# Sparse experts in a hybrid stack: tokens scattered to a region per expert in DRAM, and 23 blocks of 512 rows

## What was changed

The shared network still works on all tokens by chunks. The normalised tokens are turned to rows, and each row, with its gate and its destination beside it, is written twice by indirect DMA from GpSimd, into the region that its two experts have in DRAM; the place comes from a count of the tokens chosen before it. Then 23 blocks of 512 rows are worked off, a fixed number that covers every distribution; which expert a block has and where its rows begin is read from a table computed on the chip. A block loads its expert's split weights (128 x 2053 float32) and its rows, turns them to features by four transposes, runs one network, turns the result back by four transposes, scales it by the gate, and writes it by four indirect DMAs to two slots per token. At the end the two slots are loaded, turned, summed and added to X. The split weights are made once, during the shared chunks of the first stage, and kept in DRAM. The regions are cleared by DMA in the Mamba stage.

```diff
--- before.py
+++ after.py
...
+SUB = CH // P
+BLOCK = 512
+BT = BLOCK // P
+NBLOCK = (2 * TOK + N_EXP * (BLOCK - 1)) // BLOCK
+ROW = D + 2
+GATE, DEST = D, D + 1
+XS_ROWS = N_EXP * TOK + BLOCK
+SPILL = NBLOCK * BLOCK
+YS_ROWS = SPILL + 2 * TOK
+W_ROW = 4 * FF + NF + 1
+W1_HI, W1_LO, W2_HI, W2_LO, B1, B2 = 0, FF, 2 * FF, 3 * FF, 4 * FF, 4 * FF + NF
...
+def ffn_dram(nc):
+    xs = [nc.dram_tensor(f"moe_rows{i}", (XS_ROWS, ROW), F32, kind="Internal").ap() for i in range(2)]
+    ys = nc.dram_tensor("moe_out", (YS_ROWS, D), F32, kind="Internal").ap()
+    weights = nc.dram_tensor("moe_weights", (N_FFN, P, W_ROW), F32, kind="Internal").ap()
+    return {"xs": xs, "ys": ys, "weights": weights}
...
+def clear_rows(sp, X, dram, cleared):
+    n = XS_ROWS // P * ROW
+    width = n // 52
+    for i in range(2):
+        src = X[:, TOK:TOK + width].unsqueeze(1).to_broadcast([P, 52, width])
+        dst = dram["xs"][i].rearrange("(p r) m -> p (r m)", p=P).rearrange("p (k m) -> p k m", m=width)
+        sp.dma_start(dst, src).then_inc(cleared[i], 16)
...
-def ffn_setup(nc, ctx, name, w, raw, loaded):
...
+def ffn_phase(nc, name, X, K, w, dram, call, raw=None, loaded=None):
+    make = raw is not None
+    xs, ys, weights = dram["xs"][call], dram["ys"], dram["weights"]
+    cut, ntab = table_slices()
+    NROW, NBUF, NIN, NY = 4, 3, 4, 3
     with ExitStack() as ctx:
         ph = Phase(nc, ctx, name)
...
+            sp.wait_ge(s["table"], 2)
+            for j in range(NBLOCK):
+                i = j % NBUF
+                e = sp.value_load(which_i[0:1, j:j + 1], min_val=1, max_val=N_EXP)
+                if j >= NBUF:
+                    sp.wait_ge(s["flat"], j - NBUF + 1)
+                sp.dma_start(wbuf[i][:].bitcast(F32), weights[bass.ds(e, 1), :, :].rearrange("e p m -> (e p) m")).then_inc(w_in[i], 16)
+                if j == 0:
+                    for r in range(NROW):
+                        sp.wait_ge(scattered[r], 16 * 2 * SUB * (NCH // NROW))
+                r0 = sp.value_load(where_i[0:1, j:j + 1], min_val=0, max_val=N_EXP * TOK)
+                if j >= NIN:
+                    sp.wait_ge(s["turned"], j - NIN + 1)
+                    sp.wait_ge(s["dest"], j - NIN + 1)
+                    sp.wait_ge(s["evicted"], j - NIN + 1)
+                sp.dma_start(rin[j % NIN][:].rearrange("p j m -> p (j m)"),
+                             xs[bass.ds(r0, BLOCK), :].rearrange("(p j) m -> p (j m)", p=P)).then_inc(rin_in[j % NIN], 16)
+            for i in range(NY):
+                sp.wait_ge(sent[i], 16 * BT * len(range(i, NBLOCK, NY)))
+            for c in range(NCH):
+                i = c % NROW
+                if c >= NROW:
+                    sp.wait_ge(s["merged"], c - NROW + 1)
+                src = ys[SPILL:, :].rearrange("(k c p j) m -> c p k (j m)", k=2, c=NCH, p=P)[c]
+                sp.dma_start(back_in[i][:].rearrange("p k j m -> p k (j m)"), src).then_inc(back_loaded[i], 16)
...
+            def turn_in(c):
+                after(pe, s["rows0"], c)
                 for u in range(SUB):
+                    m = pe.transpose(bank_x[:, u * P:(u + 1) * P], X[:, c * CH + u * P:c * CH + (u + 1) * P], K["ident"][:])
+                m.then_inc(s["xt"], 1)
+            def turn_back(c):
+                pe.wait_ge(s["rows0"], c + 1)
+                after(pe, s["xn_hi"], c)
+                after(pe, s["xn_lo"], c)
+                for u in range(SUB):
+                    m = pe.transpose(bank_back[:, u * P:(u + 1) * P], rows[c % NROW][:, 0, u, 0:D], K["ident"][:])
+                m.then_inc(s["back"], 1)
...
+            def rank(c):
+                pe.wait_ge(s["chosen"], c + 1)
+                pe.wait_ge(s["carry"], c + 1)
+                out = bank_l[:, 0:SUB * N_EXP].rearrange("p (u e) -> p u e", u=SUB)
+                pe.matmul(out, before_r[:], chosen[:], start=True, stop=False)
+                for d in range(1, SUB):
+                    pe.matmul(out[:, d:, :], ones_r[:], chosen[:, 0:SUB - d, :], start=False, stop=False)
+                pe.matmul(out, ones_r[:], carry[c % 2][:].unsqueeze(1).to_broadcast([P, SUB, N_EXP]), start=False, stop=True).then_inc(s["ranked"], 1)
...
+            def shared_down(c):
+                after(pe, s["added"], c)
+                for f in range(NF):
+                    pe.wait_ge(s["h_lo"], c * NF + f + 1)
+                    t = slice(f * P, (f + 1) * P)
+                    m = split_matmul(pe, bank_down[:], shared[:, W2_HI:][:, t], shared[:, W2_LO:][:, t], h_hi[c % 2][:, f, :], h_lo[c % 2][:, f, :],
+                                     f == 0, f == NF - 1)
+                m.then_inc(s["down"], 1)
+            pe.wait_ge(s["const"], 64)
+            for i in range(-2, NCH):
+                if i + 2 < NCH:
+                    turn_in(i + 2)
+                if i >= 0:
+                    if i == 0:
+                        pe.wait_ge(s["w_lo"], 2) if make else pe.wait_ge(s["shared_in"], 16)
+                    pe.wait_ge(s["xn_lo"], i + 1)
+                    up(i, shared, xn_hi[i % 2][:], xn_lo[i % 2][:], 0)
+                if 0 <= i + 1 < NCH:
+                    turn_back(i + 1)
+                if i >= 0:
+                    up(i, shared, xn_hi[i % 2][:], xn_lo[i % 2][:], 1)
+                if 0 <= i + 1 < NCH:
+                    route(i + 1)
+                if i >= 0:
+                    shared_down(i)
+                if 0 <= i + 1 < NCH:
+                    rank(i + 1)
+            pe.wait_ge(s["prod"], NCH)
+            pe.wait_ge(s["carry"], NCH + 1)
+            pe.matmul(bank_l[:, 0:N_EXP], ones_r[:], carry[NCH % 2][:], start=True, stop=True).then_inc(s["total"], 1)
...
+            def turn(j):
+                pe.wait_ge(rin_in[j % NIN], 16 * (j // NIN + 1))
+                if j == 0:
+                    pe.wait_ge(s["rows0"], NCH)
+                if j == 1:
+                    pe.wait_ge(s["over"], 1)
+                after(pe, s["xg_lo"], j - 1)
+                for u in range(BT):
+                    m = pe.transpose(bank_t[j % 2][:, u * P:(u + 1) * P], rin[j % NIN][:, u, 0:D], K["ident"][:])
+                m.then_inc(s["turned"], 1)
+            def block_up(j):
+                pe.wait_ge(w_in[j % NBUF], 16 * (j // NBUF + 1))
+                pe.wait_ge(s["xg_lo"], j + 1)
+                for half in range(2):
+                    up(NCH + j, wbuf[j % NBUF], xn_hi[j % 2][:], xn_lo[j % 2][:], half)
+            def block_down(j):
+                n, i = NCH + j, j % NBUF
+                if j == 0:
+                    pe.wait_ge(s["added"], NCH)
+                after(pe, s["flat"], j)
+                for f in range(NF):
+                    pe.wait_ge(s["h_lo"], n * NF + f + 1)
+                    t = slice(f * P, (f + 1) * P)
+                    m = split_matmul(pe, bank_o[0][:], wbuf[i][:, W2_HI:][:, t], wbuf[i][:, W2_LO:][:, t], h_hi[n % 2][:, f, :], h_lo[n % 2][:, f, :],
+                                     f == 0, f == NF - 1)
+                m.then_inc(s["down"], 1)
+            def turn_out(j):
+                pe.wait_ge(s["flat"], j + 1)
+                after(pe, s["evicted"], j)
+                for u in range(BT):
+                    m = pe.transpose(bank_o[1][:, u * D:(u + 1) * D], flat[j % 2][:, u * P:(u + 1) * P], K["ident"][:])
+                m.then_inc(s["turned_out"], 1)
+            for j in range(-2, NBLOCK):
+                if j + 2 < NBLOCK:
+                    turn(j + 2)
+                if 0 <= j + 1 < NBLOCK:
+                    block_up(j + 1)
+                if j >= 1:
+                    turn_out(j - 1)
+                if j >= 0:
+                    block_down(j)
+            turn_out(NBLOCK - 1)
+            for c in range(NCH):
+                pe.wait_ge(back_loaded[c % NROW], 16 * (c // NROW + 1))
+                if c < NF:
+                    pe.wait_ge(s["gelu_hi"], (NCH + NBLOCK - 1) * NF + c + 1)
+                after(pe, s["joined"], c - NF + 1)
                 for u in range(SUB):
+                    out = bank_h[c % NF][:].rearrange("p (t j) -> p j t", j=SUB)[:, u, :]
+                    for k in range(2):
+                        m = pe.matmul(out, back_in[c % NROW][:, k, u, :], K["ident"][:], start=k == 0, stop=k == 1)
+                m.then_inc(s["merged"], 1)
...
+            def hidden(n, bias, f):
+                act.wait_ge(s["up"], n * NF + f + 1)
+                after(act, s["h_lo"], (n - 1) * NF + f + 1)
+                act.activation(h[:, f, :], bank_h[f][:], ACT.Gelu_apprx_tanh, bias=bias[:, f:f + 1])
+                after(act, s["down"], n - 1)
+                act.activation(h_hi[n % 2][:, f, :], bank_h[f][:], ACT.Gelu_apprx_tanh, bias=bias[:, f:f + 1]).then_inc(s["gelu_hi"], 1)
+            def normalise(c):
+                act.wait_ge(s["shift"], c + 1)
+                r = rows[c % NROW]
+                if c >= NROW:
+                    act.wait_ge(scattered[c % NROW], 16 * 2 * SUB * (c // NROW))
+                for u in range(SUB):
```

(196 more changed lines are left out.)

459 lines of the change are left out of this document (189 added, 270 removed).

## The computation

```python
x = x + mamba(_layernorm(x))
x = x + _L0_ffn_ref(_layernorm(x))
x = x + attn_b(_layernorm(x))
x = x + _L0_ffn_ref(_layernorm(x))
x = x + attn_a(_layernorm(x))
x = x + ternary_ffn(_layernorm(x))
x = x + lru(_layernorm(x))
x = x + ternary_ffn(_layernorm(x))

def _ffn(x, w1, b1, w2, b2):
    h = jax.nn.gelu(x @ w1.T + b1)          # 128 -> 512
    return h @ w2.T + b2                    # 512 -> 128
logits = xf @ router_w.T + router_b         # 8 experts
routing = jax.nn.softmax(logits, axis=-1)
sel_w, sel_idx = jax.lax.top_k(routing, 2)
sel_w = sel_w / sel_w.sum(axis=-1, keepdims=True)
comb = jnp.zeros_like(routing).at[jnp.arange(U)[:, None], sel_idx].set(sel_w)
# every expert's output on every token, times comb (0 for six of eight), summed
out = _ffn(xf, *shared) + sum(comb[:, e, None] * _ffn(xf, *spec[e]) for e in range(8))
```

## The kernel as it stood

| | |
|---|---|
| time, median of 3 runs | 3875.34 us (3867.78 to 3878.15) |
| profiled execution | 3869.72 us, span 3867.8 us |
| TensorE (PE) busy | 3268.4 us, 85% of the span |
| VectorE (DVE) busy | 2357.2 us, 61% |
| ScalarE (ACT) busy | 2079.8 us, 54% |
| GpSimd (POOL) busy | 1005.2 us, 26% |
| moved by DMA | 105.94 MB, mean 27 GB/s; 0 to 2 GB/s in slices 2 to 13 of 40 equal ones, which hold the Mamba and the first expert stage but for their ends |

### Profiler output for the unedited kernel

How to read it: one execution, slowest core, us unless ns; L and a number is a source line. 1 busy time by engine, 2 the same in 40 slices (tenths; PEclk the granted TensorE clock), 3 DMA queues, 4 the chain that set the end, 5 groups by cost and what they waited for, 6 DMA issues and landing times. The chain is left out here.

```text
span 3867.8 us, 50258 instructions
## 1 busy us (share of the span) xinstructions
PE 3268.4 (85%) x13984; PEld 1815.3 (47%) x13984; DVE 2357.2 (61%) x3377; ACT 2079.8 (54%) x3411; POOL 1005.2 (26%) x973
## 2 busy tenths in 40 slices
PE   5777877779999885799999849999974999995897
PEld 2333333347777533455555327777732222222444
DVE  4999999845555543576767365555665122334676
ACT  2323323257777610255555527777732999992434
POOL 2444444313333311011111103333322000001313
PEclk8888888879999877799999959999976999997898
DMA  2000000000000022312221120000011111112000
GB/s 83 0 1 0 0 0 0 0 2 1 0 0 0 20 66 89 80 39 50 55 47 42 29 85 1 0 0 0 0 48 66 38 42 44 44 34 54 7 0 27
DMA packets 44949, 105.94 MB, mean 27 GB/s; under 512 B 8998, under 2 KB 11607, under 8 KB 43975
## 3 DMA queue, kind: packets, MB, share of 16 engines
q1 hardware_dynamic: 44870, 105.00, 9.9%
HBM read 67.43 MB, written 33.82 MB: 26 GB/s over the span
## 5 line engine op out<-in xcount | busy, mean ns | idle before, releaser
L1407 DVE TENSOR_REDUCE attnbs_halves<-attnbs_bank_a 128x1 f32<-128x512 f32 (+3 forms) x768 | 388.6, 553 | 176.3 <-PE attnbs_bank_a L1299 140.5
L1859 ACT ACTIVATE attnas_PT<-attnas_ST 128x1024 f32<-128x1024 f32 x512 | 471.3, 1144 | 40.2 <-PE attnas_ST L1806 40.2
L1393 ACT ACTIVATE attnbs_PT<-attnbs_bank_b 128x512 f32<-128x512 f32 (+3 forms) x768 | 338.6, 497 | 236.4 <-PE attnbs_bank_b L1309 233.3
L913 POOL TENSOR_TENSOR mamba_drive<-mamba_u,mamba_b_wide 128x1024 f32<-128x1024 f32 x128 | 307.7, 2404 | 364.3 <-DVE mamba_state L872 232.6
L751 ACT ACTIVATE mamba_b_wide<-mamba_bank_b 128x512 f32<-128x512 f32 x131 | 78.0, 595 | 465.2 <-PE mamba_bank_b L626 464.9
L1297 PE MATMUL attnbs_bank_a<-attnbs_KA,attnbs_QA 120*128 120x512 f32 (+3 forms) x768 | 275.0, 382 | 56.4 <-DMA attnbs_KA<-attnb_k 56.4
L1309 PE MATMUL attnbs_bank_b<-attnbs_QA,attnbs_KA 122*128 122x512 f32 (+3 forms) x768 | 290.2, 398 | 24.9 <-ACT attnbs_PT L1393 20.2
L666 PE MATMUL mamba_bank_y<-mamba_part,const_ident 128*128 128x512 f32 x512 | 299.6, 716 | 0.0
L1817 PE MATMUL attnas_O<-attnas_PT,attnas_VA 128*32 128x512 f32 x2048 | 274.3, 608 | 8.7 <-DVE attnas_sums L1873 7.7
L1806 PE MATMUL attnas_ST<-attnas_QA,attnas_KA 32*128 32x512 f32 x1024 | 214.1, 500 | 45.7 <-DMA attnas_KA<-attna_k 44.0
L1472 POOL TENSOR_SCALAR_AFFINE_SELECT attnbs_PT<-attnbs_PT 128x256 f32<-128x256 f32 x256 | 104.1, 407 | 555.4 <-ACT attnbs_PT L1393 551.1
(11 more groups left out here) (423 smaller groups left out, 7087.9 us busy)
## 6 DMA issues: line engine op xcount, KB each, us to landing
attnbs_QA<-attnb_rel SPq DMA_DIRECT2D x16, 768.0 KB
attnas_QA<-attna_q SPq DMA_DIRECT2D x128, 64.0 KB
attnb_rel<-attnbr_rows SPq DMA_DIRECT2D x16, 384.0 KB, 3.0
attnbs_QA<-attnb_q SPq DMA_DIRECT2D x96, 64.0 KB
attnbs_KA<-attnb_k SPq DMA_DIRECT2D x96, 64.0 KB
moe_a_experts_raw<-in_ffn_w SPq DMA_DIRECT2D x2, 2304.0 KB, 12.0
attnb_experts_raw<-in_ffn_w SPq DMA_DIRECT2D x2, 2304.0 KB, 14.8
attnb_o<-attnbs_res SPq DMA_DIRECT2D x17, 256.0 KB
```

What stands on the lines that cost most here:

```text
L913: pool.tensor_tensor(drive[n % 2][:], u[g][:], b_wide[n % 4][:].unsqueeze(1).to_broadcast([P, NH, CH]), ALU.mult).then_inc(s["drive"], 1)
L1393: act.activation(PT[q % RING][:, g, 0:width], bank_b[u % RING][:, 0:width], ACT.Exp).then_inc(s["exp"], 1)
L1407: dve.tensor_reduce(halves[:, g, nt, half:half + 1], bank_a[at % RING][:, 0:width], AX.X, ALU.max).then_inc(s["maxed"], 2)
L1859: act.activation(PT[u % RING][:, 2 * pr:2 * pr + 2, :], ST[bank_of[u, pr]][:], ACT.Exp).then_inc(s["exp"], 1)
```

## Measured

The kernel now needs 1.4% more time.

The kernel with the change takes 3929.58 us against 3876.45 us before: ratio 1.0143, with an interval of 1.0118 to 1.0168. It became slower by 1.4%, little but clear of the noise (the interval excludes 1), where about 10% less had been forecast. The profiled execution took 3924.06 us.

A forecast was written before the change was run, and what follows sets the result against it. TensorE was taken to bound both expert stages: 184 us of blocks, 104 of shared chunks and 52 of the rest make 340 us against about 535, saving about 390 us over two stages; predicted 3500 us, range 3400 to 3680.

The forecast's parts named there:

- TensorE bounds the stage, and 31 units replace 72: Both expert stages: TensorE the limit; 72 units of 7.0 us become 8 shared chunks and 23 blocks per stage.
- A block takes about 8 us, and its weights land inside it: Block loop: 24 matmuls within 7.0 us plus 2.1 us; weights land in about 5.5 us; 23 blocks make 184 us.
- A shared chunk takes about 13 us: Shared network: gelus, routing chain and ranking follow one another, not overlapped with the next chunk; 104 us in all.
- Filling, table, drain and merge, 52 us: Each expert stage: filling, block table, drain of both scatters and final merge add an estimated 52 us.
- The rival: GpSimd at 3.5 us for each indirect store: Expert stages: 156 indirect stores per stage at about 3.5 us each make 546 us; chance of slower 0.08.
- a slower end: Whole kernel: 4000 us if GpSimd's stores make each stage 546 + 52 us; chance 0.08.
- Clearing lies under the Mamba stage: Mamba stage: clearing 35 MB of regions is hidden there, since that stage's DMA is idle.
- the forecast 340 us: One expert stage after the change: blocks 184 us, shared chunks 104 us, filling, table, drain and merge 52 us.
- the forecast had 535: One expert stage before the change: about 535 us, from 502 us, preparation, and splitting all weights (18 us of operations).
- the forecast 2.1: Each block: eight small fp32 matmuls (transposes) at up to 0.27 us add 2.1 us on TensorE.

## Looking back

### Why the prediction was wrong

The main cause: in the block loop the load of a block's rows was released only by the end of the matmuls that stand directly ahead of its use in TensorE's order, so load and compute took turns. In the first stage TensorE idled 132.6 us for rows in a stretch of 300 us of blocks, 7.4 us for each of 18, and a block took 15 to 17 us instead of the forecast 8. With the rows issued ahead and six row buffers instead of four, same bytes and same stores, a block took 6.48 us and the kernel 3535.51 us, 394 us less than the change as written and ratio 0.9129 to the kernel before.

Point by point:

- **TensorE bounds the stage, and 31 units replace 72.** Right of the work, not of the kernel as written. Its busy time fell from 3268.4 to 2864.7 us, but among the blocks it was busy for 166.07 of 300 us. With the rows issued ahead and six row buffers it was busy for all of 100 us of blocks, and only then does it bound them.
- **A block takes about 8 us, and its weights land inside it.** This is the step that failed. The duration of the weights' load was right (5.5 us forecast, 5.5 us measured); the place of the loads was not. The sum took a load that is shorter than a block as hidden, without asking when it is issued, and it had no term for the load of the block's rows, 260 KB that share the queue with the weights. With three weight buffers, SyncE's queue waited at the weights buffer (265.2 us of 300) until the block three ahead had been copied out, then issued the weights, and 1.14 us later the rows. The rows landed 5.2 us (median) after their issue, behind the weights, and TensorE's next instructions were the transposes of just these rows. In one block it stood idle for 7.55 us, as traced, with 12 up matmuls of another block ready behind those transposes. An order of TensorE that puts them first might have hidden part of the wait; no run tried it.
- **The lower clock was not in the sum.** After the traced pause the granted clock was 0.50 (1.2 GHz), and the 12 up matmuls started 0.43 us apart instead of the 0.23 us that the down matmuls took at 0.98: 12 x 0.20 = 2.4 us a block. It is a consequence of the idle time: with the wait gone the clock was 1.00 and the period lost 10.5 us (17.0 to 6.48), about 7.5 of idle time and 2.4 of slower matmuls, most of the rest in the four transposes ahead of them (0.77 against 0.35 us). The Trainium skill, "TensorE: Matmul & The Clock Gate", section "HAM oscillation — how this bites in real kernels", describes such a loop, whose wait for DMA brings the clock down in every pass; the trace agrees: the first of the three matmuls of an up product had a median of 628 ns over the blocks of the stage, 396 ns before.
- **Which wait it was.** Not the order of the two loads alone, and not the number of row buffers alone: with only the order changed the kernel took 3916.55 us, with only six row buffers 3924.35 us. In the first of these SyncE stood at the row buffer for 260.3 us of 300 instead, and the weights came late. With four weight buffers and six row buffers in the old order it took 3575.97 us. So the loads of this kernel need to be released a whole block ahead of use, and every wait at the head of the one queue has to allow it. The Trainium skill, "DMA: Bandwidth & Descriptors", section "Anatomy of one DMA — SWDGE (gpsimd) path", says that a semaphore wait of a DMA takes place on the issuing sequencer before dispatch. That section is about loads that GpSimd issues; the trace of SyncE's queue agrees: from 1180 to 1188 us it waited for the weights buffer and the DMA engines' busy share was 0.00.
- **A shared chunk takes about 13 us.** The sum came near what a chunk takes without its wait, and missed the wait: 21.2 to 22.4 us were measured, because GpSimd's power for a later chunk's norm stood behind eight indirect stores and VectorE waited 8.24 us for it. With the power after two of the eight stores a chunk took 13.5 us on average and the kernel 3825.25 us, 104 us less than the change as written. That this is near 13 us is in part luck: the stores and the power fill 11.8 us of a chunk on GpSimd's queue, and the 13 us had no term for them.
- **Filling, table, drain and merge, 52 us.** Mis-sized. In the first stage 24.5 us pass before the first shared up matmul (785.4 to 809.9) and 30.6 us from the start of the last store to the next stage (1335.6 to 1366.2), 55 us already without the turn from chunks to blocks.
- **The rival: GpSimd at 3.5 us for each indirect store.** Wrong, and with it the reason given for a slower end. A store held GpSimd 0.96 us, 1.27 us from start to start, 5.1 us for the four of a block, inside the 6.48 us that a block takes without the wait. The slower end was right only as a possibility; its cause was another.
- **Clearing lies under the Mamba stage.** Right, but for 3.9 us: two transfers of 16,900 KB, median 83.5 us to landing, and the last matmul of that stage starts at 785.4 us instead of 781.5 us.

With both waits removed the kernel took 3436.65 us (ratio 0.8865), and the first stage 336 us (782.2 to 1118.4) against the forecast 340 us. That these two agree is luck in part, for two errors cancel: 23 blocks at 6.48 us are 149 us instead of 184, and what is left of the 336 us beside eight chunks of 13.5 us is about 80 us instead of 52 for filling, table, drain and merge. The kernel came out below the forecast 3500 us also because the stage before took 554.2 us, where the forecast had 535. What the forecast left out is how the two in-order queues, SyncE's with its loads and GpSimd's with its stores, chain this work.

### What to carry to other kernels

A load is hidden only if it is issued at least its own latency ahead of its use, which in this kernel meant a full step. For each load, write down which event frees its buffer and which instruction needs it next: if these are neighbours on the bottleneck engine, its whole latency adds to every step, however idle the DMA is. Loads that share one issuing queue share the latest wait at its head, so buffers have to be deepened together, or the order changed along with them, and a short operation on which others wait belongs ahead of long stores in its engine's queue.

### What the runs showed of the hardware

- An indirect store of 128 rows of 512 or 520 bytes held GpSimd for 0.96 us in the blocks and 1.01 us in the chunks (means over the first stage), with 0.30 us between two.
- A load of 1,026.5 KB landed in 5.5 us (median) both with a DMA share of 0.29 over the blocks and with 0.74 (240 GB/s) once the rows were issued ahead.
- With only the order of the two loads changed, so that the rows went first, the 260 KB of rows landed in 2.8 us (median) instead of 5.2 us, and the weights, issued 1.1 us behind them, in 7.3 us instead of 5.5 us.
- With the rows issued ahead, four fp32 transposes of 128 columns kept TensorE for 0.35 us at a granted clock of 1.00 (1103.29 to 1103.64), about 0.09 us each, where 0.27 us each had been taken from the duration of a single small matmul: the duration in a row isn't the step from one to the next. This is the main reason why a block came to 6.48 us and not to 8: its eight transposes took 0.7 us instead of the forecast 2.1, its 24 matmuls 5.8 us.
